# Mixed values through DRAM in halves from a buffer of their own, and two rewritten step lists

**Profiler page.** One profiled execution on the slowest core, in us unless ns is written; L12 is line 12 of the kernel. 1 busy time (PEld: TensorE's weight loads), 2 busy tenths in 40 slices (PEclk: granted clock), 3 DMA queues, 4 the chain that ended last, 5 costly groups with the idle time before them and its releaser, 6 DMA issues.

```text
span 1360.7 us, 21174 instructions
## 1 busy us (share of the span) xinstructions
PE 1150.3 (85%) x8499; PEld 893.7 (66%) x8499; DVE 697.2 (51%) x1867; ACT 495.0 (36%) x1022; POOL 77.5 (6%) x134
## 2 busy tenths in 40 slices
PE   6879788998889888998889888998889988996566
PEld 4548555886569755886569755886569755785466
DVE  5513685347743676347743676347753676334500
ACT  4234333541534433441524433451524433432200
POOL 0010001000010001000000001000000001000000
PEclk8658876897879986898869976898869976898655
DMA  7000010302103120302103130302103030303122
GB/s 206 0 0 4 1 31 15 70 17 51 42 9 66 43 56 15 70 16 52 40 10 66 35 64 14 71 16 52 39 11 66 32 66 13 66 18 82 42 51 51
DMA packets 197520, 56.84 MB, mean 42 GB/s; under 512 B 173056, under 2 KB 193326, under 8 KB 197422
## 3 DMA queue, kind: packets, MB, share of 16 engines
q1 hardware_dynamic: 195118, 51.20, 17.7%
q10 hardware_dynamic: 2304, 4.29, 1.0%
HBM read 31.36 MB, written 24.12 MB: 41 GB/s over the span
## 4 chain that ended last, share of the span: by engine, by line
PE 72%; DVE 13%; ACT 7%; issue 4%; SPq 2%; DMA 1%; ACTq 0%; DVEq 0%
PE bank L891 10%; PE bank L712 9%; PE bank L748 9%; PE bank L638 7%; DVE negmax L1224 4%; PE bank L853 4%; PE bank L818 4%; PE bank L599 3%; ACT pa L985 3%; PE bank L653 3%; PE bank L874 3%; PE bank L563 2%; PE bank L832 2%; PE bank L905 2%; PE bank L663 2%
## 5 line engine op out<-in xcount | busy, mean ns | idle before, releaser
L985 ACT ACTIVATE pa<-bank 128x512 f32<-128x512 f32 x224 | 123.5, 596 | 119.7 <-PE bank L638 52.5
L1224 DVE TENSOR_REDUCE negmax<-bank 128x2 f32<-128x512 f32 (+1 forms) x224 | 139.0, 683 | 33.0 <-PE bank L501 17.5
L891 PE MATMUL bank<-vb,pb 128*128 128x65 f32 x1024 | 133.1, 293 | 12.9 <-issue 12.9
L891 PEld LDWEIGHTS bank<-vb,pb 128*128 128x128 f32 x1024 | 129.6, 209 | 17.7 <-issue 16.0
L1002 ACT ACTIVATE pa<-bank,b_c 128x256 f32<-128x256 f32 x256 | 107.5, 471 | 91.2 <-PE bank L712 89.9
L712 PE MATMUL bank<-xnT_a,w 128*128 128x256 f32 x512 | 137.2, 416 | 0.1
L748 PE MATMUL bank<-w,pa 128*128 128x128 f32 x1024 | 125.4, 276 | 0.0
L748 PEld LDWEIGHTS bank<-w,pa 128*128 128x128 f32 x1024 | 122.4, 192 | 3.2
L1309 DVE SCALAR_TENSOR_TENSOR x_a<-bank,wr,x_a 128x128 f32<-128x128 f32 x128 | 38.8, 344 | 149.8 <-PE bank L748 149.5
L712 PEld LDWEIGHTS bank<-xnT_a,w 128*128 128x128 f32 x512 | 101.2, 208 | 17.0 <-issue 3.5
L638 PE MATMUL bank<-pa,va 128*32 128x256 f32 (+1 forms) x1024 | 96.2, 526 | 17.1 <-ACT pa L985 14.5
(11 more groups left out here) (240 smaller groups left out, 1737.4 us busy)
## 6 DMA issues: line engine op xcount, KB each, us to landing
v_d<-vb SPq DMA_DIRECT2D x16, 512.0 KB, 4.9
vb<-v_d SPq DMA_DIRECT2D x16, 512.0 KB, 5.9
at_d<-at SPq DMA_DIRECT2D x32, 256.0 KB, 2.1
at<-at_d SPq DMA_DIRECT2D x32, 256.0 KB, 4.3
pv_d<-pvs SPq DMA_DIRECT2D x8, 512.0 KB, 2.8
pvs<-pv_d SPq DMA_DIRECT2D x16, 256.0 KB, 4.5
w<-in_L_ffn_W_dram ACTq DMA_DIRECT2D x1, 2048.0 KB, 10.6
bd<-mix_d SPq DMA_DIRECT2D x128, 8.0 KB
```

What stands on the lines that cost most here:

```text
L891: mm = pe.matmul(BB[2 + qt][:, i * (DH + 1):(i + 1) * (DH + 1)], pb[:, h % NPB, kt * T + qt * P:kt * T + (qt + 1) * P], vb[:, kt, h, :], s ...
L985: nc.scalar.activation(pa[:, e % NPA, :], BA[e % 2][:, :], ACT.Exp, scale=SC0).then_inc(S["a_ex"], 1)
L1224: nc.vector.tensor_reduce(negmax[:, i:i + ng], BA[j][:, :].rearrange("p (g k) -> p g k", g=ng), AX, ALU.max, negate=True).then_inc(S["a_mx ...
```

**Starting point.**

| what | value |
|---|---|
| median of three runs | 1359.17 us |
| profiled execution, its own time | 1362.38 us |
| span of its trace | 1360.7 us |
| TensorE matmul busy | 1150.3 us (85%) |
| VectorE busy | 697.2 us (51%) |
| ScalarE busy | 495.0 us (36%) |
| mean granted TensorE clock | 0.808 of full speed |
| TensorE's share of the chain that ended last | 72% |
| VectorE's share of that chain | 13% |

**Reference program.**

```python
x = x + _L0_xattn_ref(_layernorm(x), ctx_512, ...)   # 16 heads, self + cross
x = x + _L0_ffn_ref(_layernorm(x), ...)              # 8 experts, top 2
x = x + _L1_xattn_ref(_layernorm(x), ctx_512, ctx_512, ...)
x = x + _L1_ffn_ref(_layernorm(x), ...)

def _L1_ffn_ref(x, Wq, Wk, Wv, Ws, Wd, Wo):          # T 256, H 16, DH 64, E 8, K 2
    q = einsum('btc,hdc->bhtd', x, Wq); k = einsum('btc,hdc->bhtd', x, Wk)
    w, sel = top_k(einsum('btc,hec->bthe', x, Ws), K)
    mix_v = einsum('bthk,bthke->bthe', sigmoid(w), one_hot(sel, E))
    v = einsum('bthe,bted->bhtd', mix_v, einsum('btc,edc->bted', x, Wv))
    probs = softmax(einsum('bhid,bhjd->bhij', q * DH ** -0.5, k))
    attn = einsum('bhij,bhjd->bihd', probs, v)
    _, sel_o = top_k(einsum('btc,hec->bthe', x, Wd), K)
    mask_o = one_hot(sel_o, E).sum(axis=3)
    return einsum('bthe,bthd,efd->bthf', mask_o, attn, Wo).sum(axis=2)
```

**Patch.** The mixed values are copied from PSUM into `at`, a buffer that is free at that time, instead of into `vb`. Each half of the heads is sent to DRAM when it is there; both are read back into `vb`, in halves of the partitions, after the second half. The filling of the block diagonal `bd` and the loads of the output selection become steps of their own (`b_fill`, `b_sel`). The steps of A and B are put in another order, the entries of `AFTER_A` are changed, and the last sequence has its own list `LAST_B`, in which both mixes stand between the row maxima. The waits of `b_mix`, `b_max` and `b_shift` on TensorE follow the place of the mix among the maxima.

```diff
-            b_mm=4, b_ve=4, b_vd=32, b_vr=32, ...
+            b_mm=4, b_ve=4, b_vd0=32, b_vd1=32, b_vr=64, ...
-        STEPS_A = [("a_values", 0), *run("a_max", 0, 7), ("a_shift", 0), *run("a_score", 0, 14), ("f_load", 0),
-                   ("a_lastpv", 0), ("a_heads", 0), ("a_project", 0), ("c_kv", 0), ("a_norm2", 0),
-                   ("a_norm2_apply", 0), ("a_router", 0), *run("a_expert", 0, 5), ("f_norm", 0),
-                   ("a_expert", 5), ("a_expert", 6), ("f_norm_apply", 0), ("a_expert", 7), ("a_last", 0),
-                   ("c_norm", 0), ("f_stack", 0), ("c_norm_apply", 0), ("f_stack", 1), ("c_q", 0), ("f_stack", 2),
-                   ("c_max", 0), ("f_stack", 3), ("c_turn", 0), ("f_stack", 4), ("f_stack", 5), ("c_out", 0),
-                   ("f_stack", 6), ("f_stack", 7)]
-        STEPS_B = [("b_norm", 0), ("b_norm_apply", 0), ("b_gates", 0), ("b_split", 0), ("b_top2", 0),
-                   *run("b_split", 1, 5), ("b_top2", 1), *run("b_split", 5, 8), ("b_top2", 2), *run("b_max", 0, 8),
-                   ("b_shift", 0), ("b_score", 0), ("b_mix", 0), ("b_score", 1), ("b_mix", 1),
-                   ("b_score", 2), ("b_score", 3), ("b_attend", 0), ("b_score", 4), ("b_score", 5),
+        STEPS_A = [("a_values", 0), *run("a_max", 0, 7), ("a_shift", 0), ("a_score", 0), ("a_score", 1),
+                   ("f_load", 0), *run("a_score", 2, 14), ("a_lastpv", 0), ("a_heads", 0), ("a_project", 0),
+                   ("c_kv", 0), ("a_norm2", 0), ("a_norm2_apply", 0), ("a_router", 0), *run("a_expert", 0, 3),
+                   ("f_norm", 0), *run("a_expert", 3, 8), ("f_norm_apply", 0), ("a_last", 0), ("c_norm", 0),
+                   *run("f_stack", 0, 4), ("c_norm_apply", 0), ("c_q", 0), ("f_stack", 4), ("c_max", 0),
+                   ("f_stack", 5), ("f_stack", 6), ("c_turn", 0), ("c_out", 0), ("f_stack", 7)]
+        STEPS_B = [("b_norm", 0), ("b_norm_apply", 0), ("b_gates", 0), ("b_top2", 0),
+                   ("b_split", 0), ("b_split", 1), ("b_top2", 1), *run("b_split", 2, 5), ("b_top2", 2),
+                   *run("b_split", 5, 8), *run("b_max", 0, 8), ("b_shift", 0), ("b_score", 0), ("b_fill", 0),
+                   ("b_mix", 0), ("b_mix", 1), ("b_score", 1), ("b_sel", 0), ("b_score", 2), ("b_score", 3),
+                   ("b_attend", 0), ("b_score", 4), ("b_score", 5), ("b_attend", 1),
+                   ("b_score", 6), ("b_score", 7), ("b_attend", 2), ("b_attend", 3), ("b_weigh", 0),
+                   ("b_gather", 0), ("b_gather", 1), ("b_out", 0)]
+        AFTER_A = (65, 69, 70, 71, 71, 72, 75, 75, 76, 77, 78, 79, 79, 81, 85, 86, 86, 90, 91, 91, 92, 92, 93, 96,
+                   96, 96, 102, 103, 105, 106, 109, 109, 109, 112, 113, 114, 114, 115, 116, 116, 119, 119, 120)
+        LAST_B = [("b_norm", 0), ("b_norm_apply", 0), ("b_gates", 0), ("b_top2", 0), ("b_split", 0), ("b_top2", 1),
+                   *run("b_split", 1, 5), ("b_top2", 2), *run("b_split", 5, 8), ("b_max", 0), ("b_fill", 0),
+                   *run("b_max", 1, 4), ("b_mix", 0), ("b_sel", 0), ("b_mix", 1), *run("b_max", 4, 8),
+                   ("b_shift", 0), *run("b_score", 0, 4), ("b_attend", 0), ("b_score", 4), ("b_score", 5),
                    ("b_attend", 1), ("b_score", 6), ("b_score", 7), ("b_attend", 2), ("b_attend", 3),
-                   ("b_weigh", 0), ("b_gather", 0), ("b_gather", 1), ("b_out", 0)]
-        AFTER_A = (60, 62, 63, 64, 65, 65, 65, 67, 67, 67, 67, 69, 71, 72, 72, 72, 75, 76, 76, 77, 80, 81, 82, 82,
-                   85, 86, 86, 86, 90, 98, 99, 105, 105, 106, 112, 113, 114, 114, 117, 117, 117)
+                   ("b_gather", 0), ("b_weigh", 0), ("b_gather", 1), ("b_out", 0)]
+        LAST_AFTER = (57, 66, 75, 76, ... )
...
                     def b_mix(half):                                   # SyncE
-                        if half != 1:
-                            return
-                        for t in range(NT):
-                            sp.wait_ge(S["b_ve"], upto("b_ve", 3 + t))
-                            sp.dma_start(v_d[t].rearrange("g s h d -> (s h) g d"), vb[:, t, :, 0:DH]).then_inc(S["b_vd"], 16)
+                        groups = slice(8 * half, 8 * half + 8)
+                        for t in range(NT):
+                            sp.wait_ge(S["b_ve"], upto("b_ve", NT * half + t + 1))
+                            sp.dma_start(v_d[t, groups].rearrange("g s h d -> (s h) g d"), at[:, t, groups, :])\
+                                .then_inc(S["b_vd1" if half else "b_vd0"], 16)
+                        if half == 1:
+                            for part in range(2):
+                                sp.wait_ge(S["b_vd1" if part else "b_vd0"], upto("b_vd0", 16 * NT))
+                                for t in range(NT):
+                                    sp.dma_start(vb[64 * part:64 * part + 64, t, :, 0:DH],
+                                                 v_d[t, 8 * part:8 * part + 8].rearrange("g s h d -> (g s) h d"))\
+                                        .then_inc(S["b_vr"], 16)
+
+                    def b_sel(_):
                         sp.wait_ge(S["b_bz"], upto("b_bz", 2))
                         for i in range(T8):
                             sp.dma_start(bd_o[...], sel_d[:, i]...).then_inc(S["b_do"], 16)
-                        sp.wait_ge(S["b_vd"], upto("b_vd", 32))
-                        for t in range(NT):
-                            sp.dma_start(vb[:, t, :, 0:DH], v_d[t].rearrange("g s h d -> (g s) h d")).then_inc(S["b_vr"], 16)
...
                     def b_mix(half):                                   # ScalarE
                         for t in range(NT):
                             act.wait_ge(S["b_mm"], upto("b_mm", NT * half + t + 1))
-                            nc.scalar.copy(vb[:, t, 8 * half:8 * half + 8, 0:DH],
+                            nc.scalar.copy(at[:, t, 8 * half:8 * half + 8, :],
                                            BB[2 + t][:, :].rearrange("p (g d) -> p g d", d=DH)).then_inc(S["b_ve"], 1)
```

More of the change, by code:

```diff
@@ L219, in transformer_program @@
             b_mx=16, b_ct=1, b_cc=1, b_st=16, b_ex=16, b_mw=1, b_pd=16, b_pr=32, b_bz=2, b_md=32, b_dm=256, b_do=128,
-            b_mm=4, b_ve=4, b_vd=32, b_vr=32, b_pv=8, b_at=8, b_ad=64, b_ar0=32, b_ar1=32, b_z=2, b_zc=2, b_ro=2, b_xo=2,
+            b_mm=4, b_ve=4, b_vd0=32, b_vd1=32, b_vr=64, b_pv=8, b_at=8, b_ad=64, b_ar0=32, b_ar1=32, b_z=2, b_zc=2, b_ro=2, b_xo=2,
             a_out=16)
@@ L367, in transformer_program @@
-        AFTER_A = (60, 62, 63, 64, 65, 65, 65, 67, 67, 67, 67, 69, 71, 72, 72, 72, 75, 76, 76, 77, 80, 81, 82, 82,
-                   85, 86, 86, 86, 90, 98, 99, 105, 105, 106, 112, 113, 114, 114, 117, 117, 117)
-        assert len(AFTER_A) == len(STEPS_B)
+        STEPS_A = [("a_values", 0), *run("a_max", 0, 7), ("a_shift", 0), ("a_score", 0), ("a_score", 1),
[4 more added lines that the diff above has]
+                   ("f_stack", 5), ("f_stack", 6), ("c_turn", 0), ("c_out", 0), ("f_stack", 7)]
@@ new lines, in transformer_program @@
+        AFTER_A = (65, 69, 70, 71, 71, 72, 75, 75, 76, 77, 78, 79, 79, 81, 85, 86, 86, 90, 91, 91, 92, 92, 93, 96,
+                   96, 96, 102, 103, 105, 106, 109, 109, 109, 112, 113, 114, 114, 115, 116, 116, 119, 119, 120)
+        assert len(AFTER_A) == len(STEPS_B)
+        LAST_B = [("b_norm", 0), ("b_norm_apply", 0), ("b_gates", 0), ("b_top2", 0), ("b_split", 0), ("b_top2", 1),
+                   *run("b_split", 1, 5), ("b_top2", 2), *run("b_split", 5, 8), ("b_max", 0), ("b_fill", 0),
+                   *run("b_max", 1, 4), ("b_mix", 0), ("b_sel", 0), ("b_mix", 1), *run("b_max", 4, 8),
+                   ("b_shift", 0), *run("b_score", 0, 4), ("b_attend", 0), ("b_score", 4), ("b_score", 5),
+                   ("b_attend", 1), ("b_score", 6), ("b_score", 7), ("b_attend", 2), ("b_attend", 3),
+                   ("b_gather", 0), ("b_weigh", 0), ("b_gather", 1), ("b_out", 0)]
@@ new lines, in transformer_program, with stream_b, maxima_before @@
+        LAST_AFTER = (57, 66, 75, 76, 76, 76, 76, 76, 76, 76, 76, 89, 104, 109, 109, 109, 109, 109, 110, 110, 110,
+                   110, 117, 117, 117, 117, 117, 117, 117, 117, 117, 117, 118, 126, 129, 136, 136, 143, 147, 149,
+                   149, 154, 154)
+        assert len(LAST_AFTER) == len(LAST_B)
+        def stream_b(q):
+            return (LAST_B, LAST_AFTER) if q == B - 1 else (STEPS_B, AFTER_A)
+        def maxima_before(q, half):
+            steps = stream_b(q)[0]
+            place = steps.index(("b_mix", half))
+            count = sum(name == "b_max" for name, _ in steps[:place])
+            assert count < 8 or steps.index(("b_shift", 0)) < place
+            return count
@@ L376, in merged @@
                     timed.append((q * len(STEPS_A) + k, 0, name, i, q + 1 if name[0] == "f" else q))
-                for k, (name, i) in enumerate(STEPS_B):
-                    timed.append((q * len(STEPS_A) + AFTER_A[k], k + 1, name, i, q))
```

(24 more changed lines are left out.)

**Effect.** Run time went down by 2.7%.

The changed kernel takes 1323.13 us (median of four runs, 1322.51 to 1324.94) against 1360.18 us in the runs beside it: a ratio of 0.9729, with a 95% interval of 0.971 to 0.9749. That is about 37 us faster. The profiled execution took 1322.67 us, its trace spans 1320.9 us, and the mean granted clock rose from 0.808 to 0.847.

What follows compares the result with a forecast made beforehand. TensorE was taken to bound the kernel almost everywhere, the change acting on its gaps and granted clock. Terms: 10 + 4 + net 11 = 25 us off 1359, so 1334 us, range 1302 to 1360.

Steps and rivals of the forecast that it cites:

- the terms for the rounds: Seven other sequences: 25 us off from B's norm leaving A's row maxima, against 14 us of new waits, net 11.
- 14 us of gain: Last sequence, running alone: 10 us off from its gap and 4 us off from the clock after it.
- 10 us from the gap in the last sequence: Last sequence, before the first attend: the 12.85 us wait for the DRAM trip is mostly covered, 10 us off.
- 3 us left for a wait of the first mix on its block diagonal: Last sequence, first mix: a new wait on its block diagonal, 3 us left for it beside the 10 taken off.
- 4 us from the clock behind it: Last sequence's four attends: without the gap they could regain about 13 us of lower clock; only 4 counted.
- 3.5 us in each of seven sequences: Last layer's norm moves behind A's first score: its 2.76 us wait goes, maxima are relieved; 25 us off in all.
- 2 us in each of seven sequences: First attend, about 11 us behind the second mix: a new wait for store and load, 14 us added in all.
- The strongest way to the other side: Seven sequences: round trip costs 5 us each, lower clock lengthens attends 3.7 us each; about 1381 us; chance of slower 0.13.

**Why the time was right and its parts were not.**

The measured 1323 us lies in the range of 1302 to 1360 us, and the gain is 37 us against a forecast of 25 us. That the sum is near is luck: a missed gain and a missed loss stand against a cause that was not in it. A round is the time from one `a_values` to the next, in which stream A works on one sequence and stream B on the sequence ahead of it. Up to A's last `a_values` 44.7 us were gained where the terms for the rounds came to 11 us; from there to the end 4.9 us were lost where 14 us of gain were forecast.

**The main cause**, which the prediction did not name: the row maxima of stream B moved from among the scores of stream A into its experts. They are 16 reductions on VectorE in each sequence, 10 us (80.0 us for 128 in the whole trace). In the expert stage TensorE never waits (37.26 us busy of 37.26 us before, 35.24 of 35.24 us after), and VectorE had only 10.81 us to do there before and has 20.37 us now; the added work delays no matmul. Among the scores the maxima stand in line with A's own chains on VectorE. With norm, gates, splits, top 2, maxima and shift put back there and all else as changed, the kernel took 1355.74 us: 32.6 of the 37 us were lost. TensorE's waits for B's maxima, its splits and A's `xn_a` rose by 36.4 us; with other waits shorter, its idle time rose by 21.0 us in all and its busy time by 11.6 us, at a mean granted clock of 0.832 instead of 0.847. The end, which gives 4.9 us back, makes this share of the 37 us look larger than it is: by rounds it is 5.1 of 8.5 us (145.1, 150.2, 153.6 us). The other 3.4 us belong to the rest of the order, which was not split further; they are mostly clock, as TensorE's idle time in a round is 17.4 us before and 16.6 us with the maxima put back, and its busy time 136.2 and 133.6 us, at 0.84 and 0.89.

The steps put back stood closer together than before the change. That this alone costs time in a round is not borne out: in the kernel before, with B's first steps moved to practically the same places, the rounds stayed at 153.6 us. Not tried: those steps spread out as before, with everything else new.

**What it needs**: the maxima standing late, the mixes stand late too, and the first attend follows the second mix, start to start, at 14.5 us instead of 32.1 us. The new way through DRAM is what fits into that. With the new lists and the old way the kernel took 1376.63 us, slower than before; with the old lists and the new way 1357.69 us, against 1362.47 us beside both. Neither half of the change is worth more than 5 us alone. Together they are worth 37 us.

Point by point:

- *10 us from the gap in the last sequence, with 3 us left for a wait of the first mix on its block diagonal, and 4 us from the clock behind it.* Failed, as terms of the sum. The gap of 12.85 us did go and the wait for the block diagonal came at 3.05 us, but waits of 1.16 and 1.25 us came up beside it, and the mixes ran at the lower clock (3.68 us each instead of 3.50 and 2.19 us), as did the scores behind them. From the gates of the last sequence to its end it is 110.6 us after 114.9 us. The attends stayed at the lower clock, 13.91 us for 64 matmuls in both. And more of the seventh sequence's scores and attends now stand behind stream A's last matmul: they end 16.4 us behind it instead of 8.6 us. So the part from A's last `a_values` to the end grew by 4.9 us where 14 us of gain were forecast. With the last sequence on the list of the others the kernel took 1327.52 us, so its own list is worth 2 to 4 us.
- *3.5 us in each of seven sequences because the norm of B leaves the maxima of A.* The wait did go: 20.2 us in all became 1.1 us. As a gain of its own it did not show: in the kernel before with only B's start moved, the wait fell to 3.7 us and the rounds stayed at 153.6 us, since B's maxima then waited 23.5 us instead of 4.5 us (the kernel took 1369.80 us, the loss lying behind A's last `a_values`). A wait taken away ahead of one step can come back at the next, unless the work goes where the engine has room. Whether the wait has a part in the 3.4 us of the rest of the order is not shown.
- *2 us in each of seven sequences because the second mix stands close ahead of the first attend.* Mis-sized: 0 us in five rounds, 0.19 us in one, and 4.00 us only for the last of the seven. The room behind the mix was near the estimate (12.5 us against 11 us), but the prediction added the old store and load (4.9 and 5.9 us) though half the store is out of the way by then and the load begins beside the second store. For the old way it was right: there the waits are 1.94 to 3.53 us in six rounds and 6.66 us in the seventh.
- *The strongest way to the other side, that this wait costs much and the clock falls behind it: 1381 us.* That mechanism exists: it is the kernel with the new lists and the old way, 1376.63 us, whose first attends took 5.00 to 6.44 us in six rounds instead of 3.79 us. The changed kernel, with one wait of 0.19 us in those rounds, escapes it.

Not tried: the buffer of its own with whole stores, so which of the two, halves or buffer, does how much stays open. Stores in halves without the buffer, the load behind both stores, gave 1334.75 to 1375.11 us, with waits of 1.34 to 1.73 us ahead of the first attend in six rounds of the trace, so the halves alone are not enough.

**What to carry to other kernels.**

Where two streams are interleaved, look for the stage in which the pacing engine runs without a gap, and put the other engines' long work there; a wait that is only moved to another step of that engine in a stage where it is short is not a gain (here the rounds stayed at 153.6 us). An order and the transfer that it brings closer are one change: try them together, as each alone can look worthless. And leave some slack ahead of a dense stretch of matmuls, since a wait there can cost more than its length: behind one of 3.45 us the attend itself took 2.60 us longer.

**What the runs showed of the hardware.**

With the halves stored in DRAM from `vb`, without the buffer of its own, the trace of one execution has a wait of 1.53 us ahead of an attend that was followed by a granted clock of 0.50 (1.2 GHz), which lasted through the row maxima, with TensorE recorded as busy for all of the eight us looked at, and the round took 163.3 us; behind a wait of 1.40 us in the same trace the clock was at 1.00 (2.4 GHz) and the round took 146.9 us. A wait of 1.59 us in a later round also left the attend at its 3.76 us, so the length of the wait alone does not decide, and what does was not settled. The attends ran 32 matmuls in 7.09 us at the lower level and in 3.79 us at the higher. A dense stretch does not always win the clock back: at the end of the changed kernel the attends and the scores between them run at 0.50 with gaps of no more than 0.7 us from 1264 to 1302 us, 37.13 of 38.50 us busy. Behind the wait of 4.00 us ahead of the seventh sequence's first attend the clock was at 0.50 too, and back at 1.00 12.9 us later.

The Trainium skill, page "TensorE: Matmul & The Clock Gate", section "HAM oscillation — how this bites in real kernels", says of a kernel measured there that its matmuls behind a wait for a DMA run at the lower rate because the wait lets the clock fall, and that the loop should be ordered so that such waits do not stand between them. The traces agree: with the new lists and the old way through DRAM, behind a wait of 3.45 us for the load, the attend took 6.39 us instead of 3.79 us. The Trainium skill, same page, section "Why this matters for your kernels", says that keeping TensorE busy without a break brings the full rate. Here 13.90 of 13.90 us busy stood at 0.50 in the last attends of the kernel before, so a stretch recorded as wholly busy did not bring it back, and the measurement decides.
